# Graph attention layer 2: weights from separable products, built transposed, in place of a row softmax that TensorE transposes

## The diff under test

Exponentials of sums are written as products. With s_i and s_j as above, exp(leaky(s_i + s_j)) is the larger of exp(s_i + s_j) and exp(0.2 (s_i + s_j)). Divided by a factor that depends on the output row alone, and so drops out of the softmax, that is max(exp(0.8 s_i) exp(s_j), exp(0.2 s_j)): one tile-wide exponential of s_i for all, and two numbers per source node. The weights are built with source nodes on the partitions, so they need no transpose by TensorE; the adjacency is then needed transposed (`codeT`), and 8 DMA transposes make it from `code`. The denominators come out of the product itself, as a column of ones beside `whv`. The 8 outputs gather in four PSUM banks, two in each, over the 8 source tiles, first tiles 0 to 3, then 4 and 5, then 6 and 7. The last group of layer 3 is now (6, 8) and not 7 alone. The `all_types` pass keeps the row form.

```diff
-CENTRED = ((1, 7, 8), (2, 6, 8), (3, 7, 8))
+CENTRED = ((1, 7, 8), (2, 6, 8), (3, 6, 8))
+LIFTS = 4
+WEIGHED_ON_POOL = ((1, 1), (1, 3), (1, 5), (1, 7))
...
+def attention_by_columns(t, w):
+    w0, w1, w2, w3 = w
+    g0, g1, g2 = GROUPS[2]
+    c0, c1, c2 = [("columns", 2) + g + (0,) for g in GROUPS[2]]
+    r0, r1, r2 = [("rows", 2) + g + (0,) for g in GROUPS[2]]
+    order = [("fill",) + r0, ("fill",) + c0, ("empty",) + t[0], ("empty",) + t[1], ("fill",) + c1, ("fill",) + c2]
+    order += [("peaks",), ("fill",) + w0, ("spread",), ("fill",) + r1, ("fill",) + r2, ("shifts",)]
+    order += [("raised", 0), ("factor", 0), ("raised", 1), ("fill",) + w1, ("fill",) + w2, ("fill",) + w3]
+    lifts = [("lift", hf, j) for hf in range(2) for j in range(R) if (hf, j) not in WEIGHED_ON_POOL]
+    weighs = [("weigh", hf, j) for hf in range(2) for j in range(R)]
+    order += lifts[0:1] + weighs[0:1] + [("empty",) + w0, ("empty",) + w2]
+    order += lifts[1:2] + weighs[1:2] + [("empty",) + w1, ("empty",) + w3]
+    order += lifts[2:5] + [("factor", 1)] + lifts[5:] + weighs[2:]
+    order += [("gather", 0, 4, j) for j in range(R)] + [("take", 0, 2), ("take", 2, 4)]
+    g0, g1, g2 = GROUPS[3]
+    t0 = ("turn_h", 3) + g0 + (0,)
+    order += [("stats", 3) + g0, ("rstd", 3) + g0] + norm(3, *g0)
+    order += [("gather", 4, 6, j) for j in range(R)] + [("take", 4, 6), ("stats", 3) + g1, ("rstd", 3) + g1]
+    order += norm(3, *g1)
+    order += [("gather", 6, 8, j) for j in range(R)] + [("fill",) + t0, ("take", 6, 8)]
     return order
...
+                        for r in range(R) if not all_types else ():
+                            sp.wait_ge(adj_in[r], 16)
+                            sp.dma_start_transpose(codeT[:, :, r * P:(r + 1) * P], code[:, r, :]
+                                                   ).then_inc(adj_turned[r], 16)
...
+                        elif ev[0] == "weigh" and ev[1:] in WEIGHED_ON_POOL:
...
+                            nc.gpsimd.tensor_scalar(weighed(hf, j), s_j[:, hf * HALF:(hf + 1) * HALF],
+                                                    raised[:, 0, j:j + 1], raised[:, 1, j:j + 1], ALU.mult, ALU.max
+                                                    ).then_inc(unmasked_pool, 1)
...
+                            nc.gpsimd.tensor_tensor(weighed(hf, j), weighed(hf, j),
+                                                    codeT[:, j, hf * HALF:(hf + 1) * HALF], ALU.mult
+                                                    ).then_inc(weighed_pool, 1)
...
+                        elif ev[0] == "gather":
+                            _, b, e, j = ev
...
+                            wait_weighed(pe, b // 4, j)
+                            for t in range(b, e):
+                                o = (t % 4) * P
+                                mm = nc.tensor.matmul(gathered(t), weighed(b // 4, j)[:, o:o + P], whv[:, j, :],
+                                                      start=j == 0 and t % 2 == 0, stop=j == R - 1 and t % 2 == 1)
+                                if j == R - 1 and t % 2:
+                                    mm.then_inc(gather_done, 1)
...
+                        elif ev[0] == "raised":
+                            which = ev[1]
+                            act.wait_ge(shift_done, 3 if which else 1)
+                            nc.scalar.activation(raised[:, which, :], columns[:, 1, :], ACT.Exp,
+                                                 scale=0.2 if which else 1.0,
+                                                 bias=shift[:, 1 + which:2 + which]).then_inc(raised_done, 1)
+                        elif ev[0] == "factor":
...
+                            nc.scalar.activation(s_j[:, hf * HALF:(hf + 1) * HALF], banks[bank_of(st)], ACT.Exp,
+                                                 scale=0.8, bias=shift[:, 0:1]).then_inc(factor_done, 1)
+                        elif ev[0] == "lift":
...
+                            nc.scalar.activation(lifted(n), s_j[:, hf * HALF:(hf + 1) * HALF], ACT.Identity,
+                                                 scale=raised[:, 0, j:j + 1]).then_inc(lift_done, 1)
...
+                        elif ev[0] == "peaks":
+                            dve.wait_ge(filled, steps.index(("columns", 2) + GROUPS[2][2] + (0,)) + 1)
+                            nc.vector.tensor_reduce(peak[:, :], columns, AX.X, ALU.max).then_inc(peak_done, 1)
+                        elif ev[0] == "shifts":
...
+                        elif ev[0] == "weigh" and ev[1:] not in WEIGHED_ON_POOL:
...
+                            nc.vector.scalar_tensor_tensor(weighed(hf, j), lifted(n), raised[:, 1, j:j + 1],
+                                                           codeT[:, j, hf * HALF:(hf + 1) * HALF], ALU.max, ALU.mult
+                                                           ).then_inc(weighed_dve, 1)
+                        elif ev[0] == "take":
+                            _, b, e = ev
+                            dve.wait_ge(gather_done, b // 2 + 1)
+                            for t in range(b, e):
+                                ins = nc.vector.reciprocal(den_inv[:, t:t + 1], gathered(t)[:, D:D + 1])
+                            settled(ins)
+                            for t in range(b, e):
+                                nc.vector.scalar_tensor_tensor(xs[:, t, :], gathered(t)[:, 0:D], den_inv[:, t:t + 1],
+                                                               xs[:, t, :], ALU.mult, ALU.add).then_inc(x_added, 1)
```

More of the change, by code:

```diff
@@ L145, in order_of @@
     order += [("warm", 6, (2,) + g0, OUT)] + [("stats", 2) + g2, ("rstd", 2) + g2] + norm(2, *g1) + [on_dve, ("empty",) + t0, on_act]
-    order += [("fill",) + t1, ("fill",) + t2, ("fill",) + s0, ("empty",) + t1, ("empty",) + t2]
+    order += [("fill",) + t1, ("fill",) + t2]
+    if all_types:
+        order += attention_by_rows((s0, s1, s2), (t1, t2), (w0, w1, w2, w3))
+    else:
+        order += attention_by_columns((t1, t2), (w0, w1, w2, w3))
+    g0, g1, g2 = GROUPS[3]
+    t0, t1, t2 = [("turn_h", 3, b, e, 0) for b, e in GROUPS[3]]
@@ new lines, in order_of @@
+    third = third_layer(all_types)
+    order += [("stats", 3) + g2, ("rstd", 3) + g2] + ([] if all_types else [("fill",) + t1])
+    order += [("warm", 6, (3,) + g2, SPARE), ("empty",) + t0, ("empty",) + t1]
+    scaled = [("empty", "scaled", 3) + g + (0,) for g in GROUPS[3][1:]]
+    halves = [("front0_half", 3, 0, third, hf) for hf in range(2)] if not all_types else []
+    relus = [("relu_half", 3, 0, third, hf) for hf in range(2)] if not all_types else []
+    on_act, on_dve = norm(3, *g2)
@@ new lines, in order_of @@
+    order += [on_dve, on_act] + both(*t2) + halves + relus + scaled
+    order += [("split_val", 3) + g for g in GROUPS[3]]
+    beside = {(4, "A"): [("witness_rows",)], (6, "A"): [("witness_count",)], (8, "A"): [("witness_redo",)]}
+    loop = tile_loop(LOOPS["3, all types" if all_types else "3"], 3, third, {} if all_types else beside)
+    if not all_types:
+        loop.remove(("front1", 3, 0, third))
+        loop.remove(("front0", 3, 0, third))
+        loop.remove(("relu", 3, 0, third))
+        last = ("front1", 3, R - 1, third + R - 1)
+        loop.remove(last)
+        loop.insert(loop.index(("turn", 3, R - 3, third + R - 3)), last)
+        last = ("exp", 3, R - 1, third + R - 1)
+        loop.remove(last)
+        loop.insert(loop.index(("turn", 3, R - 2, third + R - 2)), last)
@@ L147, in order_of, with third_layer, attention_by_rows @@
+    order += loop
+    return order
+def third_layer(all_types):
+    return 2 * R if all_types else R
+def attention_by_rows(s, t, w):
+    s0, s1, s2 = s
+    w0, w1, w2, w3 = w
+    g0, g1, g2 = GROUPS[3]
+    order = [("fill",) + s0, ("empty",) + t[0], ("empty",) + t[1]]
     order += [("fill",) + w0, ("fill",) + s1, ("fill",) + s2, ("fill",) + w1]
     order += [("empty",) + s0, ("empty",) + w0, ("empty",) + s1, ("empty",) + s2]
-    g0, g1, g2 = GROUPS[3]
-    t0, t1, t2 = [("turn_h", 3, b, e, 0) for b, e in GROUPS[3]]
+    t0, t1 = [("turn_h", 3) + g + (0,) for g in (g0, g1)]
@@ L160, in order_of @@
[L160 to L165, removed]
-    order += [("split_val", 3) + g for g in GROUPS[3]]
@@ L169, in order_of @@
-    beside = {(4, "A"): [("witness_rows",)], (6, "A"): [("witness_count",)], (8, "A"): [("witness_redo",)]}
[L170 to L181, removed]
@@ L182, in order_of @@
-    order += loop
+              (10, "D"): [("fill",) + t0] + norm(3, *g1) + [("fill",) + t1]}
+    return order + tile_loop(LOOPS["2"], 2, R, beside)
+def attention_by_columns(t, w):
+    w0, w1, w2, w3 = w
+    g0, g1, g2 = GROUPS[2]
[10 more added lines that the diff above has]
+    order += [("gather", 0, 4, j) for j in range(R)] + [("take", 0, 2), ("take", 2, 4)]
+    g0, g1, g2 = GROUPS[3]
+    t0 = ("turn_h", 3) + g0 + (0,)
[3 more added lines that the diff above has]
+    order += [("gather", 6, 8, j) for j in range(R)] + [("fill",) + t0, ("take", 6, 8)]
```

(106 more changed lines are left out.)

84 lines of the change are left out of this document (54 added, 30 removed).

## The computation

```python
def _L2_gnn_ref(h, adj, W, a):
    Wh = jnp.einsum('bnd,de->bne', h, W)
    a_src, a_dst = (a[:D_out], a[D_out:])
    s_i = Wh @ a_src
    s_j = Wh @ a_dst
    e = jax.nn.leaky_relu(s_i[:, :, None] + s_j[:, None, :], negative_slope=0.2)
    e = jnp.where(adj == 0, -jnp.inf, e)
    attention = jax.nn.softmax(e, axis=-1)
    return jnp.einsum('bij,bjd->bid', attention, Wh)

h = jnp.maximum(_layernorm(x, axis=-1), 0.0)
x = x + _L2_gnn_ref(h, adj, L2_gnn_W, L2_gnn_a)
```

## The kernel as it stood

| | before |
|---|---|
| time, median of 3 runs | 151.08 us (150.82 to 151.26) |
| profiled execution, span of its slowest core | 150.8 us |
| spans of the 8 cores in it | 147.4 to 150.8 us |
| PE busy | 133.8 us (89%) |
| DVE busy | 118.7 us (79%) |
| ACT busy | 111.2 us (74%) |
| POOL busy | 67.8 us (45%) |

### Its profile

How to read it: one execution, slowest core, us unless ns; L and a number is a source line. 1 busy time by engine, 2 the same in 40 slices (tenths; PEclk the granted TensorE clock), 3 DMA queues, 4 the chain that set the end, 5 groups by cost and what they waited for, 6 DMA issues and landing times.

```text
span 150.8 us, 3512 instructions; the slowest of 8 cores (147.4 to 150.8 us)
## 1 busy us (share of the span) xinstructions
PE 133.8 (89%) x1257; PEld 109.2 (72%) x1259; DVE 118.7 (79%) x360; ACT 111.2 (74%) x211; POOL 67.8 (45%) x83
## 2 busy tenths in 40 slices
PE   5949999899997989989988959999999789999690
PEld 5937457474873769969977939999994468777680
DVE  0735899898889999865998998999767689888860
ACT  3126488978876767899776999999576997887820
POOL 1579035799300003470653799920558075652000
PEclk9986999999999999999999999999999999999999
DMA  4874997000000000000000000000000000002011
GB/s 126 143 164 51 166 141 138 0 0 7 0 0 0 0 4 0 4 4 0 4 0 0 4 0 0 2 0 7 0 0 4 0 0 0 4 0 70 2 50 32
DMA packets 3748, 4.26 MB, mean 28 GB/s; under 512 B 272, under 2 KB 2448, under 8 KB 3728
## 3 DMA queue, kind: packets, MB, share of 16 engines
q0 software_dynamic: 1152, 2.10, 9.1%
q1 hardware_dynamic: 2576, 1.90, 5.2%
HBM read 5.57 MB, written 0.52 MB: 40 GB/s over the span
## 4 chain that ended last, share of the span: by engine, by line
PE 64%; DVE 12%; ACT 9%; issue 6%; DMA 5%; SPq 1%; POOL 0%; ACTq 0%; DVEq 0%
PE turned L833 10%; PE out_ps L871 8%; DMA w_early<-in_early 5%; PE scores L462 4%; PE scores L464 4%; PE scores L463 4%; PE out_ps L462 3%; PE out_ps L464 3%; PE out_ps L463 3%; ACT probs L1034 3%; DVE scores L1257 2%; PE scores L817 1%; PE scores L813 1%; PE scores L814 1%; PE turned L670 1%
## 5 line engine op out<-in xcount | busy, mean ns | idle before, releaser
L833 PE MATMUL turned<-ident,probs 128*128 128x128 f32 x192 | 25.4, 275 | 4.5 <-ACT probs L1034 3.4
L1034 ACT ACTIVATE probs<-z,exp_bias 128x1024 f32<-128x1024 f32 x24 | 27.6, 1151 | 0.0
L833 PEld LDWEIGHTS turned<-ident,probs 128*128 128x128 f32 x192 | 21.2, 141 | 7.4 <-ACT probs L1034 6.3
L511 POOL TENSOR_TENSOR rstd<-var_eps,minus_half 128x4 f32<-128x4 f32 (+2 forms) x13 | 10.4, 797 | 34.6 <-DVE minus_mean L1140 34.5
L1362 DVE TENSOR_TENSOR pT<-turned,pT 128x512 f16<-128x512 f32 x32 | 20.5, 683 | 3.7 <-ACT pT L1050 3.6
L1050 ACT ACTIVATE pT<-turned 128x512 f16<-128x512 f32 x32 | 17.4, 597 | 3.9 <-PE turned L833 3.9
L462 PE MATMUL out_ps<-val_hi,pT 128*128 128x128 f16 x112 | 19.5, 219 | 0.5 <-DVE xs L1376 0.5
L464 PE MATMUL out_ps<-val_hi,pT 128*128 128x128 f16 x112 | 19.5, 219 | 0.0
L463 PE MATMUL out_ps<-val_lo,pT 128*128 128x128 f16 x112 | 19.5, 219 | 0.0
L576 POOL TENSOR_TENSOR z<-s_j,minus 128x1024 f32<-128x1024 f32 x7 | 15.2, 2210 | 3.2 <-ACT s_j L976 3.2
L985 ACT ACTIVATE probs<-scores 128x512 f32<-128x512 f32 x16 | 9.6, 598 | 8.0 <-DVE scores L1257 8.0
(11 more groups left out here) (264 smaller groups left out, 338.1 us busy)
## 6 DMA issues: line engine op xcount, KB each, us to landing
code<-in_adj POOLq DMA_DIRECT2D x8, 256.0 KB, 9.2
xs<-in_x SPq DMA_DIRECT2D x2, 256.0 KB, 4.1
w_later<-in_later SPq DMA_DIRECT2D x1, 384.0 KB, 8.4
w_early<-in_early SPq DMA_DIRECT2D x1, 256.0 KB, 8.0
out_x<-xs SPq DMA_DIRECT2D x1, 256.0 KB, 2.3
w_early<-in_early SPq DMA_DIRECT2D x1, 195.5 KB, 8.0
out_x<-xs SPq DMA_DIRECT2D x1, 128.0 KB, 3.6
out_x<-xs SPq DMA_DIRECT2D x2, 64.0 KB, 2.4
```

The source lines that it names most:

```text
L833: mm = nc.tensor.transpose(turned[:, hf, j * P:(j + 1) * P], probs[:, g % 2, c * P:(c + 1) * P], ident[:, :])
L1034: nc.scalar.activation(probs[:, g % 2, :], z[:, g % Z, :], ACT.Exp, bias=exp_bias[:, g % 2:g % 2 + 1], accum_out=row_sum[:, g % 4:g % 4 + ...
```

## Forecast, written ahead of the run

TensorE was taken to bound layer 2; without its transposes layer 3 would start near 106.1 instead of 113.3 us, about 7 us earlier, of which 6.5 was kept: 151.1 - 6.5 = 144.6 us, range 142.3 to 148.6.

## Measured

The kernel now needs 1.2% more time.

| | before | after |
|---|---|---|
| time, median of 5 runs | 151.08 us (150.70 to 151.46) | 152.95 us (152.94 to 155.41) |
| ratio to before | | 1.0122, 95% interval 1.0101 to 1.0143 |
| span of core 1 in the profiled execution | 147.4 us | 149.2 us |

What follows compares the result with a forecast made beforehand.

Steps and rivals of the forecast that it cites:

- GpSimd's four tiles: Layer 2's second half: four weight tiles take 7 us from about 90.7 us, ready near 98, about when wanted.
- a fall of TensorE's granted clock around the new idle stretches: Rival: TensorE's clock falls there, the gain is eaten, kernel near 153 us; slower in all given 0.10.
- The transposes by DMA: Before layer 2: the DMA transposes of the adjacency have some 50 us of slack.
- a delay as a rival: DMA transposes delay the adjacency's rows or finish after 87 us; kernel near 153 us; slower in all given 0.10.
- The longer chain in front: Before layer 2's products: 5 us from s_j's filling at 82.25 us, so products start about 87.4 us.
- The products: Layer 2: 64 block products cost 14.3 us, TensorE the bound, ending at 101.7 us, 102.5 with waits.
- The chain behind them: Last product to layer 3's last transposes: 2.66 us before, about 0.9 us added for a second tile.

## Afterwards

### Why the prediction was wrong

**Main cause.** The change hands four of the sixteen 128x512 weight tiles to GpSimd, and TensorE can't finish until it has them. They took 14.8 us (87.16 to 101.92 us on core 1), so the second half of the products took 16.6 us where TensorE needs 7.2 (32 products of 0.224 us). With those four tiles on ScalarE and VectorE the kernel took 145.91 us against 152.95, 3.4% faster than before where it had been 1.2% slower.

The order of the products made the wait dearer. TensorE made all products of output tiles 4 and 5, then all of tiles 6 and 7, though both pairs use the same eight weight tiles and lie in banks of their own. So 18 products stood behind GpSimd's last tile, of which only 4 need it: an estimated 0.9 us of work (4 of 0.224 us) where 6.44 us followed. No run tried the pairs side by side.

The times here are of core 1, before and after, which runs 2.9 us ahead of the core whose rows the forecast used. **The step that failed** is "GpSimd's four tiles cost about 0.52 + 1.1 us, 1.6 to 1.75 with the step between, 7 us", with all four ready near 98 us (95 us on core 1). They cost 14.8 us and were ready at 101.92. Two parts, both measured:

- The price of the first operation was taken from another one, a multiplication and addition (1.04 us for 128x1024, so 0.52 for 128x512). Multiplication and maximum takes 2.07 us alone: (2.07 - 0.52) x 4 = 6.2 us. With addition in place of the maximum and all else equal it took 0.77 us; constants in place of the numbers per partition changed little (1.92 us). The Trainium skill, "GPSIMD Engine Reference", section "4.1 Engine selection", advises VectorE for elementwise add, multiply and maximum on a tile: GpSimd is called about twice as slow on two inputs, and roughly at line rate on one. The runs agree with the advice: VectorE's maximum and multiplication in one took 0.74 us, GpSimd's two operations 2.07 + 1.15. They differ on the one-input part: with one tile as input GpSimd took 0.77 us for multiplication and addition, but 1.56 for multiplication alone and 2.07 with the maximum.
- Prices taken alone were used for work done side by side. Beside VectorE's weighings GpSimd's operations took 2.39, 1.48 and 3.00 us in place of 2.07, 1.15 and 2.07, together 1.6 us more, and one of VectorE's took 1.65 in place of 0.74. The Trainium skill, "SBUF — State Buffer", section "SBUF: two separate sides", says that a VectorE operation with two inputs in SBUF and a GpSimd operation that reads SBUF exclude one another for a whole instruction. The weighings are of that kind, and the rows agree that both are slowed: a GpSimd operation that ran beside VectorE's next work, additions out of PSUM and statistics, took 2.07 us (95.33 to 97.40), as it does alone. An exclusion for the whole instruction is not what they show. GpSimd's operation of 3.00 us (91.11 to 94.11) takes 2.07 alone, so it was under way from 92.04 us at the latest, and VectorE still made its last weighing in its usual 0.74 us, from 93.3 to 94.0.

**The clock.** The prediction named a fall of TensorE's granted clock around the new idle stretches as a rival, with the kernel near 153 us. That 152.95 us were measured is chance, as the clock is the smaller part. It fell inside the products, after TensorE had been busy for 0.60 of 2.00 us (94 to 96 us), waiting for GpSimd. The last 18 products (36 instructions) took 6.44 us at mostly 1.2 GHz; with dummy products in the waits they took 4.20 us at 2.4 GHz and the kernel 150.87 us. So of the 8.4 us lost against the forecast about 2.1 are the clock's, and only because of the wait. The Trainium skill, "TensorE: Matmul & The Clock Gate", section "Part 1: The HAM clock gate", says that the throttled clock is the default and activity releases it. The rows agree: the granted share was 0.50 when TensorE came back from the wait, stayed so from 102 to 106 us while it was busy all the time, and was 0.90 on average from 106 to 108.4 us.

**The transposes by DMA** were said to have slack, with a delay as a rival. Right: layer 2 starts at 78.06 us against 78.08 before, the last transpose was issued at 31.3 us, and the kernel with nothing on GpSimd keeps them and takes 145.91 us.

**The longer chain in front** of the products was put at 5 us from the filling of s_j. Right: 79.39 to 84.42 us on core 1, 5.0 us. **The products** of the first half were put at 7.2 us and took 7.4.

**The chain behind them** was put at 2.66 + 0.9 = 3.5 us. This step failed too: it took 4.7 us in the changed kernel (108.42 to 113.14) and 6.3 us with nothing on GpSimd (100.18 to 106.53, on a core that runs 0.8 us behind core 1). The sum followed the last group of tiles alone. With nothing on GpSimd the path runs past it, through the first group (four tiles): VectorE makes all weight tiles before it takes the first outputs, so that group's statistics are ready only at 99 us, near the products' end at 100.2. From the chain of waits of that kernel, on the same core:

```profile
99.02 1.01 POOL rstd L612
...
100.40 1.66 ACT hn L1080 x4
...
102.19 0.64 PE out_ps L786 x4
...
104.67 0.74 DVE src_lo L1360
...
105.75 0.65 DVE hn L1337
```

The first group is normalised and transposed (100.40, 102.19), VectorE takes the low parts of it (104.67), and only then comes the normalisation of the last tile (105.75), which stands behind them in VectorE's order. This costs 6.3 - 3.5 = 2.8 us against the forecast; its products ended as forecast, at 100.18 - 0.8 = 99.4 us on the time of core 1, against 101.7 - 2.9 = 98.8 to 102.5 - 2.9 = 99.6. In the changed kernel the same operations of VectorE stand before the last normalisation (110.98 to 112.51 us); there the chain is 4.7 - 3.5 = 1.2 us longer than the forecast's. That the path runs past TensorE is also seen on core 1 of the kernel with nothing on GpSimd: there the products ended 22.6 us after layer 2's start in place of 21.3, and the last transposes still came after 27.4 us, against 27.7. No run changed VectorE's order; it is read from the traces. The longer chain can account for 145.9 us in place of the 144.6 forecast, but that run's interval (ratio 0.9572 to 0.9741, so 144.6 to 147.2 us) is as wide as this difference.

So the gain of the new form of the computation is real (ratio 0.9657 with no tile on GpSimd). The forecast failed on the engine that four of the tiles were given to, and by less on the chain behind the products.

### What to carry to other kernels

Price an operation on GpSimd by a row with the same pair of operations, not the same instruction name, and in the company that it will have: multiplication and maximum took 2.07 us where multiplication and addition took 0.77, and beside VectorE's two-input operations 1.71. When a helper engine gets a fixed share of the tiles that a reduction needs, compute when its last tile is ready, because that and not its mean load ends the wait; with 2 tiles in place of 4 the loss was gone. Look also at what stands behind that tile in the waiting engine's order without needing it: here 14 of 18 products. The wait cost twice here, once itself and once, 2.1 us, in the clock of the products that had queued behind it.

### What the runs showed of the hardware

- On GpSimd, fp32, 128x512, alone: multiplication and addition 0.77 us, multiplication 1.56 us, multiplication and maximum 2.07 us (1.92 with constants). That one operation costs twice as much as two was not expected.
- Beside VectorE's weighings, which have two inputs in SBUF, both engines are slowed: GpSimd from 0.77 to 1.71 us and from 1.15 to 1.47 us, VectorE from 0.74 to 1.65 us. Beside VectorE's statistics and its additions out of PSUM GpSimd's multiplication and maximum took 2.07 us, as alone.
- Eight DMA transposes of a 128x1024 fp16 tile, 3.7 us each from issue to landing at the median on core 1 (one took 15.2), ran beside the loading of the adjacency and left the start of layer 2 where it was (78.06 us against 78.08).
